# Projection weights loaded in the attention stage, the first region turned between projections, and two norms moved into the first region's steps

**Trace summary.** One profiled execution on the slowest core, in us unless ns is written; L12 is line 12 of the kernel. 1 busy time (PEld: TensorE's weight loads), 2 busy tenths in 40 slices (PEclk: granted clock), 3 DMA queues, 4 the chain that ended last, 5 costly groups with the idle time before them and its releaser, 6 DMA issues. The chain is left out here.

```text
span 2690.9 us, 30802 instructions
## 1 busy us (share of the span) xinstructions
PE 2273.4 (84%) x10163; PEld 1633.3 (61%) x10164; DVE 1174.8 (44%) x1882; ACT 746.6 (28%) x1282; POOL 738.9 (27%) x616
## 2 busy tenths in 40 slices
PE   6995888877899999999999999999656770999980
PEld 4672333335777878989878888887524440566640
DVE  3333777645464444343444434444257752111114
ACT  4222555512222223222232322222212220212211
POOL 0002666534122622111222112122244414000016
PEclk8996999987999999999999999999877775999995
DMA  6538476241233643131331322213242217411215
GB/s 250 204 142 234 134 213 183 63 153 52 97 128 117 245 166 114 63 118 49 135 135 62 135 94 104 104 62 145 78 156 86 88 41 252 172 65 62 67 63 186
DMA packets 105384, 337.72 MB, mean 126 GB/s; under 512 B 10176, under 2 KB 10560, under 8 KB 89088
## 3 DMA queue, kind: packets, MB, share of 16 engines
q1 hardware_dynamic: 79072, 253.31, 28.0%
q0 software_dynamic: 18736, 64.50, 6.5%
q10 hardware_dynamic: 7504, 19.01, 1.8%
HBM read 240.62 MB, written 96.03 MB: 125 GB/s over the span
## 5 line engine op out<-in xcount | busy, mean ns | idle before, releaser
L1332 POOL TENSOR_TENSOR e_w_lo<-e_w_raw,e_w_hi 128x512 fp32r<-128x512 f32 x192 | 261.0, 1359 | 955.8 <-ACT e_w_hi L1525 955.8
L1381 PE MATMUL e_h<-e_x_hi,e_w_hi 128*128 128x512 f32 (+1 forms) x1024 | 362.8, 354 | 22.4 <-ACT e_branch_g_raw L1517 13.9
L1382 PE MATMUL e_h<-e_x_lo,e_w_hi 128*128 128x512 f32 (+1 forms) x1024 | 360.1, 352 | 0.0
L1383 PE MATMUL e_h<-e_x_hi,e_w_lo 128*128 128x512 f32 (+1 forms) x1024 | 360.0, 352 | 0.0
L1634 DVE CAST e_g_hi<-e_g_raw 128x640 fp32r<-128x640 f32 (+1 forms) x192 | 90.6, 472 | 603.4 <-ACT e_g_raw L1517 602.8
L1420 PE MATMUL e_y<-e_w_hi,e_g_hi 128*128 128x512 f32 x832 | 329.4, 396 | 0.0
L1421 PE MATMUL e_y<-e_w_lo,e_g_hi 128*128 128x512 f32 x832 | 325.0, 391 | 0.0
L1422 PE MATMUL e_y<-e_w_hi,e_g_lo 128*128 128x512 f32 x832 | 324.7, 390 | 0.0
L1517 ACT ACTIVATE e_g_raw<-e_h,e_b_sb 128x512 f32<-128x512 f32 (+1 forms) x256 | 155.8, 609 | 449.2 <-PE e_h L1383 441.4
L1525 ACT ACTIVATE e_w_hi<-e_w_raw 128x512 fp32r<-128x512 f32 x192 | 121.3, 632 | 377.4 <-PE e_y L1422 372.5
L1381 PEld LDWEIGHTS e_h<-e_x_hi,e_w_hi 128*128 128x128 f32 x1024 | 193.8, 189 | 52.1 <-DVE e_w_lo L1624 12.6
(11 more groups left out here) (273 smaller groups left out, 3187.6 us busy)
## 6 DMA issues: line engine op xcount, KB each, us to landing
e_w_raw<-in_w SPq DMA_DIRECT2D x96, 1024.0 KB, 6.8
dispatch<-zero_rows POOLq DMA_DIRECT2D x19, 1024.0 KB, 9.8
qk_parts<-a_parts SPq DMA_DIRECT2D x16, 1024.0 KB, 4.3
a_stacks<-qk_parts SPq DMA_DIRECT2D x32, 512.0 KB, 8.0
wmod_sb<-in_wmod SPq DMA_DIRECT2D x12, 1024.0 KB, 8.2
ctx_t<-dispatch SPq DMA_DIRECT2D x8, 1280.0 KB, 7.9
expert_out<-ctx_t ACTq DMA_DIRECT2D x8, 1280.0 KB, 8.4
e_x<-dispatch SPq DMA_DIRECT2D x39, 256.0 KB, 2.6
```

The source lines that it names most:

```text
L1332: pool.tensor_tensor(w2l[:, c % 2, :], w2_raw[:, c // GROUP % 2, c % GROUP, :], w2h[:, c % 2, :].bitcast(F32), ALU.subtract).then_inc(w2_s ...
L1381: pe.matmul(out, wh[:, c, :], xh[:, c, rows], start=(c == 0), stop=False)
L1382: pe.matmul(out, wh[:, c, :], xl[:, c, rows], start=False, stop=False)
L1383: mm = pe.matmul(out, wl[:, c, :], xh[:, c, rows], start=False, stop=(c == KC - 1))
```

**Old kernel.**

- time, median of 3 runs: 2695.81 us (2684.65 to 2701.72)
- profiled execution, its own time: 2692.72 us
- span of the profile: 2690.9 us
- TensorE busy: 2273.4 us (84%)
- VectorE busy: 1174.8 us (44%)
- ScalarE busy: 746.6 us (28%)
- GpSimd busy: 738.9 us (27%)
- mean granted TensorE clock: 0.919

**Reference program.**

```python
x = x + ga * _L0_attn_ref(h, ...)                  # ends with out = ctx @ Wproj.T + bproj
h = _layernorm(x, axis=-1) * (1 + cb) + sb
x = x + gb * _L0_ffn_ref(h, ...)

# inside _L0_ffn_ref
logits = xt @ gate_w
probs_full = jax.nn.softmax(logits, axis=-1)
top_p, top_i = lax.top_k(probs_full, K)            # K = 2 of E = 8 experts, capacity CAP
...
h = gelu(jnp.einsum('ecd,edf->ecf', buf, w1) + b1[:, None, :])
y = jnp.einsum('ecf,efd->ecd', h, w2) + b2[:, None, :]
a = jnp.einsum('ecr,erd->ecd', gelu(jnp.einsum('ecd,edr->ecr', buf, wd)), wu)
...
sh = gelu(xt @ sw1 + sb1) @ sw2 + sb2              # the shared expert, on all rows
sh = sh + gelu(xt @ swd) @ swu
out = out + 0.2 * sh
```

**Patch.** The projection weights get a buffer that outlives the attention stage; attention uses it for the values of batch 0, and SyncE loads the weights into it once the last group that reads those values is done. TensorE no longer waits for weights and bias before the projections. Two turns of the first region stand after projection 11 and two after the last; router 1 stands behind them. VectorE splits the first region's rows after batch 1's norm, ahead of batch 2's sum and statistics. In the first region's steps VectorE shifts batch 2 (after step 0), sums and takes the statistics of batch 3 (step 1), makes its columns (step 2) and shifts it (step 5); routers 2 and 3, the square root, the centering and the scaling of batch 3 move accordingly. The next region's branch is split at step 12 instead of 4. The count of chosen experts comes after the last hidden part instead of before it.

```diff
--- before.py
+++ after.py
@@ -490,7 +490,7 @@
     loaded, v_loaded = [k.sem(f"a0_stack_loaded{i}") for i in range(RING)], [k.sem(f"a0_v_loaded{b}") for b in range(B)]
-    x_loaded = k.sem("x_loaded")
+    x_loaded, w_loaded = k.sem("x_loaded"), k.sem("a0_wproj_loaded")
     consts, zero_ready, zero_stored = k.sem("a0_consts"), k.sem("zero_ready"), k.sem("zero_stored")
@@ -501,7 +501,9 @@
         stacks = k.sb("a0_stacks", [P, RING, 2, 4, S], F32R, stack=st)
-        v = k.sb("a0_v", [P, B, TB, D], stack=st)
+
+        v_rest = k.sb("a0_v", [P, B - 1, TB, D], stack=st)
+        v = [wproj] + [v_rest[:, b, :, :] for b in range(B - 1)]
         ones, zeros = k.sb("a0_ones", [P, HN], stack=st), k.sb("zero_rows", [P, 1, D], stack=st)
@@ -536,7 +538,7 @@
                 def load_v(b):
-                    sp.dma_start(v[:, b, :, :], k.v_rows[b]).then_inc(v_loaded[b], 16)
+                    sp.dma_start(v[b][:, :, :], k.v_rows[b]).then_inc(v_loaded[b], 16)
@@ -557,7 +559,10 @@
                         load_stacks(g + RING)
+                sp.wait_ge(weighed, TB * ((QUADS - 1) * B + 1))
+                sp.dma_start(wproj[:, :, :], ins["wproj"]).then_inc(w_loaded, 16)
                 sp.wait_ge(x_loaded, 16 * B)
+                sp.wait_ge(w_loaded, 16)
@@ -618,7 +623,7 @@
                         col = g // B * P + HN * a
-                        mm = pe.matmul(ctx[HN * a:HN * (a + 1), :], v[:, g % B, t, col:col + HN], prob[:, t, a, :],
+                        mm = pe.matmul(ctx[HN * a:HN * (a + 1), :], v[g % B][:, t, col:col + HN], prob[:, t, a, :],
                                        start=(t == 0), stop=(t == TB - 1))
@@ -1159,7 +1164,7 @@
         assert NT == FC
-        wproj, bias = sb("wproj", [P, KC, D]), sb("bproj", [P, D])
+        bias = sb("bproj", [P, D])
         x_raw, y_sb = late[:, 0:5, :], late[:, 5:10, :]
@@ -1289,7 +1294,6 @@
-                sp.dma_start(wproj[:, :, :], ins["wproj"]).then_inc(proj_loaded, 16)
                 sp.dma_start(bias[:, :], ins["bproj"].broadcast_to([P, D])).then_inc(proj_loaded, 16)
@@ -1322,7 +1326,7 @@
                     for c in range(FC):
-                        if isinstance(v, int) and v == 0 and c == 1:
+                        if isinstance(v, int) and v == 0 and c == 4:
                             norm.scale(pool, B - 1)
@@ -1357,7 +1361,7 @@
                         if first:
-                            pe.wait_ge(router.t_taken, 2 * TB)
+                            pe.wait_ge(router.t_taken, TB)
                     elif c in (None, 1):
@@ -1430,13 +1434,13 @@
                         if isinstance(v, int) and v == 0:
-                            router.tensor(pe, 2)
                             for a in range(2, STEPS - 1):
                                 hidden(a, a % 2, used)
                                 output(a - 1, (a - 1) % 2, used)
-                                if a == 5:
+                                if a == 2:
+                                    router.tensor(pe, 2)
+                                if a == 7:
                                     router.tensor(pe, 3)
-                            count()
                             return last_steps(used)
@@ -1450,6 +1454,8 @@
                         hidden(STEPS - 1, 0, used)
+                        if isinstance(v, int) and v == 0:
+                            count()
                         if not after:
@@ -1479,17 +1485,20 @@
                               stop=True).then_inc(counted, 1)
-                pe.wait_ge(proj_loaded, 32)
                 for n in range(10):
                     project(n // TB, n % TB)
                 router.tensor(pe, 0)
-                for n in range(10, 14):
+                for n in (10, 11):
                     project(n // TB, n % TB)
+                for c in (0, 1):
+                    turn(0, 4, c, first=True)
+                for n in range(12, NT):
+                    project(n // TB, n % TB)
+                for c in (2, 3):
+                    turn(0, 4, c, first=True)
+
+                pe.wait_ge(xt_split, KC)
                 router.tensor(pe, 1)
-                for n in range(14, NT):
-                    project(n // TB, n % TB)
-                for c in range(KC):
-                    turn(0, 4, c, first=True)
                 loops(pe, body)
@@ -1533,12 +1542,14 @@
                             for c in range(FC):
                                 step(c // 8, c % 8, used)
-                                if c == 0:
+                                if c == 1:
                                     router.scalar(act, 2)
-                                    center(B - 1)
-                                if c == 4:
+                                    norm.root(act, 3)
+                                if c == 2:
+                                    center(3)
+                                if c == 6:
                                     router.scalar(act, 3)
-                                if c == 7:
+                                if c == 8:
                                     act.wait_ge(exp_in, 1)
                                     act.activation(logits[:, :, :], logits[:, :, :], ACT.Exp).then_inc(exp_out, 1)
@@ -1562,14 +1573,15 @@
-                for b in range(2):
-                    norm.root(act, b)
-                    center(b)
-                    router.scalar(act, b)
+                norm.root(act, 0)
+                center(0)
+                router.scalar(act, 0)
+                norm.root(act, 1)
+                center(1)
+                take_x(0, 4)
+                router.scalar(act, 1)
                 norm.root(act, 2)
                 center(2)
-                take_x(0, 4)
-                norm.root(act, 3)
                 loops(act, body)
@@ -1609,7 +1621,7 @@
                     for a in range(STEPS):
-                        if a == 4 and after:
+                        if a == (12 if isinstance(v, int) and v == 0 else 4) and after:
                             dve.wait_ge(y_done, STEPS * v + 1)
@@ -1740,27 +1752,33 @@
                 def beside(v, a):
-                    if v == 0 and a == 3:
-                        norm.shift(dve, B - 1)
-                    if v == 0 and a == 7:
+                    if v == 0 and a == 0:
+                        norm.shift(dve, 2)
+                    if v == 0 and a == 1:
+                        norm.add(dve, 3)
+                        norm.statistics(dve, 3)
+                    if v == 0 and a == 2:
+                        norm.columns(dve, 3)
+                    if v == 0 and a == 5:
+                        norm.shift(dve, 3)
+                    if v == 0 and a == 8:
                         chances()
-                    if v == 0 and 9 <= a <= 14:
+                    if v == 0 and 10 <= a <= 15:
                         next(chosen, None)
                     if v == 1 and 1 <= a <= 12:
                         next(placed, None)
-                dve.wait_ge(proj_loaded, 32)
+                dve.wait_ge(proj_loaded, 16)
                 project(0, range(TB))
-                for b in range(B):
+                for b in range(3):
                     norm.add(dve, b)
                     norm.statistics(dve, b)
-                    if b + 1 < B:
-                        project(b + 1, range(0, 2))
+                    project(b + 1, range(0, 2))
                     norm.columns(dve, b)
-                    if b + 1 < B:
-                        project(b + 1, range(2, TB))
+                    project(b + 1, range(2, TB))
+                    if b < 2:
                         norm.shift(dve, b)
-                    if b == 2:
+                    if b == 1:
                         split_branch(0, 0)
                         split_x(0, 4)
@@ -2367,9 +2385,10 @@
             ctx_t = k.sb("ctx_t", [P, QUADS, B, S], stack=ctx_stack)
-            attention0(k, ctx_t)
+            wproj = k.sb("wproj_sb", [P, KC, D], stack=ctx_stack)
+            attention0(k, ctx_t, wproj)
             k.retire("a0_", "x_", "zero_")
-            project_and_experts0(k, ctx_t, logits, routing)
+            project_and_experts0(k, ctx_t, wproj, logits, routing)
         k.retire("p_", "rt0_", "r0_", "e0_")
             weights = Experts1Weights(k, weight_stack)
```

More of the change, by code:

```diff
@@ L481, in _, with attention0 @@
                         dve.tensor_copy(v[:, t, :], bank(("v", b, t))).then_inc(gen_free[G[("v", b, t)] % GEN], 1)
-def attention0(k, ctx_t):
+def attention0(k, ctx_t, wproj):
     nc, ins = k.nc, k.ins
@@ L1119, in _, with project_and_experts0 @@
                 dve.tensor_copy(routing.scatter_row[:, :, :], row[:, :, :]).then_inc(rows_done, 1)
-def project_and_experts0(k, ctx_t, logits, routing):
+def project_and_experts0(k, ctx_t, wproj, logits, routing):
     nc, ins = k.nc, k.ins
```

**After the run.** New time over old: 0.9921, so faster.

The changed kernel takes 2673.88 us (median of 6 runs, 2670.0 to 2676.99) against 2694.65 beside it: ratio 0.9921, 95% interval 0.9901 to 0.9941, about 21 us. The span of one profile is 2670.2 us against 2690.9.

What follows compares the result with a forecast made beforehand. TensorE's serial chain was taken as the bound, so idle time removed ahead comes off the end: 5.5 + 10 + 8.5 - 2, about 22 us off, predicting 2672 us, with 2659 to 2690 holding it 8 times in 10.

Steps and rivals of the forecast that it cites:

- Weights during attention: Ahead of the projections: TensorE should start about when VectorE enters the stage, at 551.11 instead of 556.75 us; minus 5.5 us.
- Two turns between projections and the first region's split ahead of batch 2's norm: At the third turn and first step: TensorE's waits of 10.42 and 1.41 us should shrink to about 2; minus 10 us.
- only moves: Router 1, in TensorE's chain ahead of the steps: changes place only, with no time put on the move.
- The next region's branch split at step 12: First region's steps: TensorE's 8.52 us wait at 691.93 for split weights should go; minus 8.5 us.
- Given back in the steps: VectorE's steps: batch 2's shift delays the second step's weights, plus 2 us; batch 3's sum and statistics hide behind router 2.
- The clock: TensorE's clock: fewer holes may raise it from 0.82, minus 1 us at most.
- Small terms put at nothing: VectorE's first bias sum: its load moves up, four banks can fill first; ScalarE: two more table loads fall into idle time.
- The feared late arrival of the third weight group: Expert steps: weights queued behind batch 3's rows land some 15 us late, norm work adds 20; about 2707 us, over 1% slower 0.05.

**Why the prediction was right.**

The forecast was 2672 us; the measured median is 2673.88, ratio 0.9921 (0.9901 to 0.9941), about 21 us off where the sum said 22. (From the median of 2695.81 the sum itself gives 2673.8; 2672 was named without a further term.) The change is faster because it takes holes out of TensorE's serial chain ahead of the expert steps and inside the first region's steps: the stage from attention's last product to the scatter rows, which VectorE writes in the second region, fell from 279.9 us to 263.3 and 260.5 in two profiles of the changed kernel, while what follows it took 1867.8 to 1875.0 us in all profiles, with no sign of the change. Below, "the 17 gelus" are those of the first region's steps on ScalarE, a measure of how long the steps took. Point by point:

- **Weights during attention, so that the projections start as soon as the stage opens: forecast 5.5 us.** The hole ahead of the projections went from 11.64 us to 5.84, where only the barrier is left. With that part alone the kernel took 0.9981 of before (0.9967 to 0.9995), about 5 us with an interval of 1 to 9. Right.
- **Two turns between projections and the first region's split ahead of batch 2's norm: forecast 10 us.** TensorE's waits of 10.42 and 1.41 us became one of 1.58, and the stretch from first projection to first gelu fell by 10.6 us. Right in size, but three statements were too wide. The turns between projections do not carry it: with all four behind the last projection the kernel took 2672.12 us. The split's new place needs the norms' move: with batches 2 and 3 normed ahead of the steps again TensorE waited 14.52 us for the first gelu, though most came back in the steps and the time, 2680.25 us (ratio 0.9937, 0.9912 to 0.9961), is not clear of the changed kernel's. And router 1, which "only moves", was put at nothing: behind the last turns it took 9.8 us, mostly at half speed (0.50 granted from 618 to 624 us), where it had taken 6.0. In another profile with the same code up to the first gelu it took 6.8, and that gelu came 81.5 us after the first projection and not 84.8.
- **The next region's branch split at step 12, so that VectorE no longer waits for its load: forecast 8.5 us.** Alone it brought 0.9965 (0.9951 to 0.9978), about 9.4 us: the hole cost 11.0 us from gelu to gelu with the slow products behind it, and 3.1 came back behind router 3. Put at step 6 in the changed kernel, the split waits 10.05 us for its load and the kernel takes 2689.71 us. Right.
- **Given back in the steps: forecast 2 us, for the shift of batch 2.** This is the term that was mis-sized. The 17 gelus took 110.69 us against 111.71, so almost all of the branch's 11.0 us was given back. Batch 2's shift, ahead of the second hidden block's weight split on VectorE, made TensorE wait 3.35 us and then run slow products: 10.13 us between two gelus that stand 4.22 apart when the shift is moved behind that split. That move alone brought 2668.00 and 2668.10 us against 2673.88 and 2676.95 for the changed kernel: 6 to 9 us by the medians, 6 to 7 by the ratios.
- **The clock, forecast minus 1 at most, since there are fewer holes.** Behind the routers it went the other way. Behind router 3, where the kernel before ran at full speed, the changed kernel was granted 0.55 from 690 to 696 us, and the time from gelu to gelu there was 14.44 us and not 11.28. Of eight profiles in which the branch's hole was gone and router 3 stood in one piece, seven took 14.2 us or more there; the three with that hole took 11.3. Behind router 2 half speed stood in the kernel before as well (0.72 from 666 to 672 us) and comes and goes: 15.89 and 14.14 us in the changed kernel, 12.55 and 12.53 in two kernels with the same code there.
- **Small terms put at nothing.** VectorE's first bias sum waited for a load until 557.53 us, and TensorE, which began at 545.89, shows no wait for it in the 36.96 us that follow. The square root inside the steps, with its two table loads on ScalarE, cost nothing either at full speed: the two gelu intervals around router 2 come to 16.69 us with it (12.53 and 4.16) and without it (11.25 and 5.44).

So the three gains were right and the giving back too small: the stage gained 16.6 us in one profile of the changed kernel and 19.4 in the other, where 22 were forecast. With the weights early and the branch at step 12 alone together the kernel took 2681.80 us, so turns, split and norms together, with what they give back, were worth 5 to 8 us, where 10 less 2 were forecast. The spans of the profile before and of the first one after differ by 20.7 us all the same, because attention, which the change does not touch in its order, ended 5.05 us earlier. That is the execution's: its last product started anywhere from 538.12 to 545.20 us, and at 538.23 in a kernel whose attention was the old one to the letter. The nearness of 2672 and 2673.88 is in part luck, within an interval of about 16 to 27 us for the gain. The feared late arrival of the third weight group showed on VectorE (a wait of 9.17 us at 694) and not on TensorE, which had no hole there.

What stays open is why router 1 mostly runs slow in its new place and why half speed mostly comes behind router 3 when the hole ahead of it goes; the runs show that they do, and not what decides it. Part of it is the execution: the same code around router 3, with the later shift, took 11.25 us in one profile and 14.41 in another. The Trainium skill, "TensorE: Matmul & The Clock Gate", Part 1, says that the number of slow products at the start of one kernel varies from run to run; the traces show such a variation behind the routers too, with these two numbers. Taking routers 2 and 3 apart left less of it in one profile (103.42 us for the 17 gelus against 110.69) and gained about 4 us by the medians, which the intervals do not separate from nothing.

**What to carry to other kernels.**

When work is moved off the path into an engine's loop, look at which operand of the next step stands behind it in that engine's order: a 2.5 us shift ahead of a weight split cost about 6 us of the kernel, and with the shift behind the split TensorE waited there for 0.90 us at most. A piece on TensorE that needs little from the others, such as a router, is cover for their work; cut into parts it covers less (with router 2 in three parts a wait of 4.56 us came back). Before a gain is booked to a stage, compare the landmarks ahead of it, for they can move by several microseconds with unchanged code (attention's last product started from 538.12 to 545.20 us). And when a hole is taken out, time what follows it too: the stretch around router 3 took 11.3 us with the branch's hole ahead of it, and 14.2 to 14.4 in most profiles without.

**What was not expected of the hardware.**

TensorE's granted clock fell to about 0.5, its lower level of 1.2 GHz, without a hole: behind 7 us of a router's products of 128 and 8 columns, with waits of at most 0.24 us, the next stretch was granted 0.51, and the time from gelu 2 to gelu 3 was 15.89 us where another execution of nearly the same work took 12.53 at 1.00. One kernel met both: 11.25 and 14.41 us around router 3. Removing holes did not raise the clock by itself: over the whole span 0.919 was granted in the kernel before, and 0.921 and 0.919 in two profiles of the changed one.
